# Self attention of a decoder layer: query rows transposed by VectorE and a trip through DRAM, last tile's turn and transfers in another order

## The edit

For tiles 2 to 31 the four TensorE transposes of the normalised rows are gone. VectorE transposes the rows in squares of 32 into `spare`, SyncE writes that to DRAM (256 KB) and reads it back with four transfers in turned order into `normed`, and ScalarE and VectorE split it from there, both after the exponential and the turning of the exponentials of the tile before it. The last tile's exponentials are turned by TensorE, as the first tile's are, without the trip through DRAM; the twelve weight blocks are turned three at a time behind each quarter of the last weighing. The factors of batches 1 to 3 are loaded in halves over six tiles, with their statistics on every second tile, and the weights of cross attention row by row in the three tiles before the last three; the first context rows are loaded once the last exponential and its turning no longer need their place.

```diff
         spare = sb("spare", [P, D])
+        normed_by_row = normed[:, :].rearrange("p (c a k) -> p a c k", a=QB, k=SQUARE)
+        n_squares = spare[:, :].rearrange("p (a c r) -> p a c r", a=QB, r=SQUARE)
+        raw_nT = normed[:, :].rearrange("p (i c r) -> p c i r", i=QB, r=SQUARE)
         raw = [prob[:, j, :] for j in range(NB)] + [out[:, :], x_add[:, :], spare[:, :]]
...
+        PIECES = NB // 2
+        SCALES_TO = 2 * (B - 1)
+        WEIGHTS_FROM = tiles - 3 - len(weights)
...
+                def move_n(t):
+                    sp.wait_ge(turned, t + 3)
+                    sp.dma_start(turned_n, spare[:, :]).then_inc(n_out, 16)
+                    sp.wait_ge(n_out, 16 * (t - 1))
+                    for a in range(QB):
+                        sp.dma_start(normed[a * SQUARE:(a + 1) * SQUARE, :].rearrange("k (i n) -> k i n", n=P),
+                                     turned_n[:, a * P:(a + 1) * P].rearrange("(i k) n -> k i n", k=SQUARE)).then_inc(n_in, 16)
+
+                def load_weight(w, r):
+                    sp.dma_start(scale[:, w, r, :], weights[w][r * P:(r + 1) * P, :]).then_inc(weights_in[w], 16)
...
-                for t in range(2):
-                    if t > 0:
+                def ask(t):
+                    if not (isinstance(t, int) and t == 0):
                         load_add(t)
                         store(t - 1)
                     load_norm(t + 3)
+                    move_n(t + 2)
                     move(t + 1)
-                    load_scale(t + 2)
-                with sp.Fori(0, tiles - 5) as t:
-                    load_add(t + 2)
-                    store(t + 1)
-                    load_norm(t + 5)
-                    move(t + 3)
+
+                load_add(0)
+                for t in range(SCALES_TO):
+                    ask(t)
+                    for j in range(t % 2 * PIECES, t % 2 * PIECES + PIECES):
+                        load_scale(t // 2 + 1, j)
+                with sp.Fori(0, WEIGHTS_FROM - SCALES_TO) as t:
+                    ask(t + SCALES_TO)
                 sp.wait_ge(scaled_to, NB * (tiles - S // P) + NB + 1)
-                for w, weight in enumerate(weights):
-                    sp.dma_start(scale[:, w, :, :], weight.rearrange("(r p) n -> p r n", p=P)).then_inc(weights_in[w], 16)
+                for t in range(WEIGHTS_FROM, tiles - 3):
+                    ask(t)
+                    for n in range((t - WEIGHTS_FROM) * DC, (t - WEIGHTS_FROM + 1) * DC):
+                        load_weight(n // DC, n % DC)
                 for t in (tiles - 3, tiles - 2, tiles - 1):
                     load_add(t)
                     store(t - 1)
-                    if t < tiles - 1:
+                    if t == tiles - 3:
+                        move_n(t + 2)
                         move(t + 1)
-                sp.wait_ge(p_out, 16 * (tiles - 1))
+                sp.wait_ge(exped, tiles + 2)
                 sp.dma_start(opening.rows[:, 0, 0:FULL, :],
                              context[0][0:FULL * P, :].rearrange("(r p) n -> p r n", p=P)).then_inc(rows_in, 16)
-                sp.wait_ge(pT_low, NB * tiles + NB)
+                sp.wait_ge(k_turned, T1C + 2 * NB)
                 sp.dma_start(opening.rows[:, 1, 0:FULL, :],
                              context[0][FULL * P:2 * FULL * P, :].rearrange("(r p) n -> p r n", p=P)).then_inc(next_rows_in, 16)
...
-                def turn_first_p(j):
+                def turn_end_p(t, j):
                     if j == 0:
-                        pe.wait_ge(exped, 3)
-                    if j >= len(first_ps):
-                        pe.wait_ge(pT_low, NB + j - len(first_ps) + 1)
+                        pe.wait_ge(exped, t + 3)
+                    if j >= len(end_ps):
+                        pe.wait_ge(pT_low, NB * (t + 1) + j - len(end_ps) + 1)
                     for n in range(KB):
-                        last = pe.transpose(first_ps[j % 2][:, n, :], prob[:, j, n * P:(n + 1) * P], ident[:, :])
+                        last = pe.transpose(end_ps[j % 2][:, n, :], prob[:, j, n * P:(n + 1) * P], ident[:, :])
                     last.then_inc(k_turned, 1)
...
                 def tile(t, ahead):
-                    first = isinstance(t, int) and t == 0
-                    for j in range(NB) if ahead >= 1 else ():
-                        if first and j == NB - 1:
-                            turn_first_p(0)
-                            turn_first_p(1)
+                    ends = isinstance(t, int) and t in (0, tiles - 1)
+                    for j in range(NB - 1) if ahead >= 1 else ():
                         score(t + 1, j)
-                    if ahead >= 2:
-                        turn(t + 2)
-                    for n in range(AHEAD) if ahead == 0 else ():
-                        turn_last(n)
+                    for j in range(2) if ends else ():
+                        turn_end_p(t, j)
+                    if ahead >= 1:
+                        score(t + 1, NB - 1)
                     for j in range(NB):
                         weigh(t, j)
-                        if first and j + 2 < NB:
-                            turn_first_p(j + 2)
-                        if ahead == 0 and AHEAD + j < GROUPS_W:
-                            turn_last(AHEAD + j)
+                        if ends and j + 2 < NB:
+                            turn_end_p(t, j + 2)
+                        for n in range(FULL) if ahead == 0 else ():
+                            turn_last(FULL * j + n)
                     for n in range(GROUPS_W, LAST_GROUPS) if ahead == 0 else ():
                         turn_last(n)
...
+                def high_moved_n(t):
+                    act.wait_ge(scored, NB * t)
+                    act.wait_ge(n_in, 16 * QB * (t - 1))
+                    act.activation(nT[0][:, :, :].rearrange("p c (i r) -> p c i r", r=SQUARE), raw_nT,
+                                   ACT.Copy).then_inc(nT_high, 1)
+
...
-                def high_first_p(j):
-                    act.wait_ge(k_turned, T1C + j + 1)
-                    act.activation(pT[0][:, j * KB:(j + 1) * KB, :], first_ps[j % 2], ACT.Copy).then_inc(pT_high, 1)
+                def high_end_p(t, j):
+                    if j == 0:
+                        act.wait_ge(weighed, t + 2)
+                    act.wait_ge(k_turned, T1C + (0 if t == 0 else NB) + j + 1)
+                    act.activation(pT[0][:, j * KB:(j + 1) * KB, :], end_ps[j % 2], ACT.Copy).then_inc(pT_high, 1)
...
                 def tile(t, ahead):
-                    for n in range(AHEAD) if ahead == 0 else ():
-                        high_last(n)
-                    if isinstance(t, int) and t == 0:
-                        high_first_p(0)
-                        high_first_p(1)
-                        high_n(t + 2)
-                        high_first_p(2)
-                        high_first_p(3)
-                    else:
-                        for j in range(NB):
+                    ends = isinstance(t, int) and t in (0, tiles - 1)
+                    for j in range(NB):
+                        if ends:
+                            high_end_p(t, j)
+                        else:
                             high_p(t, j)
-                        if ahead >= 2:
-                            high_n(t + 2)
-                    for n in range(AHEAD, LAST_GROUPS) if ahead == 0 else ():
+                        for n in range(FULL) if ahead == 0 and j >= 2 else ():
+                            high_last(FULL * (j - 2) + n)
+                    for n in range(2 * FULL, LAST_GROUPS) if ahead == 0 else ():
                         high_last(n)
                     if ahead >= 1:
                         exp(t + 1)
+                    if ahead >= 2:
+                        high_moved_n(t + 2)
 
...
                     dve.tensor_scalar_add(var[:, :], mean_var[:, 1:2], EPS).then_inc(stat, 1)
-                    dve.wait_ge(turned, t + 2)
+                    if isinstance(t, int) and t <= 2:
+                        dve.wait_ge(turned, t + 2)
+                    else:
+                        dve.wait_ge(nT_low, t)
                     dve.wait_ge(root, t + 3)
                     dve.tensor_scalar(normed[:, :], x_norm[:, :], mean_var[:, 0:1], rstd[:, 0:1],
                                       ALU.subtract, ALU.mult).then_inc(normal, 1)
 
+                def turn_n(t):
+                    dve.wait_ge(normal, t + 3)
+                    if isinstance(t, int) and t == 2:
+                        dve.wait_ge(v_low_pool, POOL_V)
+                    else:
+                        dve.wait_ge(n_out, 16 * (t - 2))
+                    dve.transpose(n_squares, normed_by_row).then_inc(turned, 1)
+
                 def low_n(t):
                     dve.wait_ge(nT_high, t + 1)
                     dve.tensor_tensor(nT[1][:, :, :], nT_ps[:, :, :], words(nT[0][:, :, :]), ALU.subtract).then_inc(nT_low, 1)
+
+                def low_moved_n(t):
```

(82 more changed lines are left out.)

## The computation

```python
def _L0_attn_ref(q, k, v, ...):        # q = layernorm(x): 4 x 1024 x 512; k, v: 1 x 2048 x 512
    step = s // 4
    scale = q[:, ::step].reshape(b, -1)           # 4 rows of q per batch: one factor per key
    qk = jnp.einsum('bsd,btd->bst', q, k)
    scaled_qk = qk * scale[:, None, :]
    softmax_qk = jax.nn.softmax(scaled_qk, axis=-1)
    return jnp.einsum('bst,btv->bsv', softmax_qk, v)
x = x + _L0_attn_ref(_layernorm(x), k, v, ...)
```

## The kernel as it stood

| | before |
|---|---|
| median of 3 runs | 3819.49 us |
| the profiled execution | 3817.16 us, span 3815.3 us |
| TensorE busy | 3730.7 us (98%) |
| VectorE, ScalarE, GpSimd busy | 63%, 38%, 44% |
| granted TensorE clock, mean | 0.993 |
| copy out to `turned_p`, 1024 KB | 3.8 us from issue to landing |
| copy back from `turned_p`, 256 KB each, four a tile | 4.6 us from issue to landing |

### Its profile

One profiled execution on the slowest core, in us unless ns is written; L12 is line 12 of the kernel. 1 busy time (PEld: TensorE's weight loads), 2 busy tenths in 40 slices (PEclk: granted clock), 3 DMA queues, 4 the chain that ended last, 5 costly groups with the idle time before them and its releaser, 6 DMA issues. The chain is left out here.

```text
span 3815.3 us, 62978 instructions
## 1 busy us (share of the span) xinstructions
PE 3730.7 (98%) x18664; PEld 2480.3 (65%) x18665; DVE 2386.6 (63%) x6129; ACT 1434.0 (38%) x1793; POOL 1687.6 (44%) x984
## 2 busy tenths in 40 slices
PE   8999999999988999999999999999999999999998
PEld 7888888788876544444444444454444777777886
DVE  6544444344466888888888888888888543434235
ACT  3222222222333455545555455545555221222332
POOL 2222222200023776677666766676665222312334
PEclk9999999999999999999999999999999999999999
DMA  6444444555565122222211222222211434327679
GB/s 203 125 128 131 134 121 121 162 199 187 180 196 180 36 58 58 58 56 58 58 29 34 58 58 59 58 56 58 48 31 40 157 123 138 111 89 257 213 279 340
DMA packets 245485, 446.75 MB, mean 117 GB/s; under 512 B 20024, under 2 KB 104536, under 8 KB 241244
## 3 DMA queue, kind: packets, MB, share of 16 engines
q1 hardware_dynamic: 215196, 366.37, 33.3%
q0 software_dynamic: 14752, 49.29, 3.6%
q10 hardware_dynamic: 15264, 27.79, 1.9%
HBM read 262.21 MB, written 181.17 MB: 116 GB/s over the span
## 5 line engine op out<-in xcount | busy, mean ns | idle before, releaser
L1165 DVE CUSTOM_DVE_ANT_0 xf_unread<-xa_mx_ps,mask_q 128x402 bf16<-128x402 f32 x1984 | 1033.7, 574 | 279.0 <-PE xa_mx_ps L1158 152.8
L1788 ACT ACTIVATE probs<-xa_scores 128x1024 f32<-128x1024 f32 (+1 forms) x416 | 417.5, 1024 | 417.6 <-PE xa_scores L1662 411.5
L1788 ACT ACTIVATE xa_probs<-xa_scores 128x1024 f32<-128x1024 f32 (+1 forms) x416 | 417.3, 1024 | 387.0 <-PE xa_scores L1662 387.0
L1662 PE MATMUL xa_scores<-mask_t,ident_b 128*128 128x512 bf16 (+1 forms) x1664 | 549.4, 388 | 0.0
L1623 POOL TENSOR_TENSOR xa_sums<-xa_sums,xa_probs 128x1024 f32<-128x1024 f32 x220 | 519.6, 2383 | 18.1 <-POOL xa_sums L1623 15.9
L1623 POOL TENSOR_TENSOR xa_sums<-xa_sums,probs 128x1024 f32<-128x1024 f32 x220 | 519.4, 2380 | 18.1 <-POOL xa_sums L1623 14.6
L1158 PE MATMUL xa_mx_ps<-xa_kp,queries 96*128 96x402 f32 x1024 | 364.7, 418 | 0.0
L1158 PE MATMUL xa_mx_ps<-xf_kp,queries 96*128 96x402 f32 x960 | 342.1, 418 | 0.0
L1656 PE MATMUL xa_scores<-queries,xf_kp 97*128 97x512 f32 (+1 forms) x832 | 284.7, 423 | 15.1 <-ACTq L1810 8.3
L1158 PEld LDWEIGHTS xa_mx_ps<-xa_kp,queries 96*128 96x128 f32 x1024 | 181.7, 189 | 169.4 <-DVE xf_maxima L1165 107.8
L1656 PE MATMUL xa_scores<-queries,xa_kp 97*128 97x512 f32 (+1 forms) x832 | 284.5, 423 | 1.8 <-ACT probs L1788 1.8
(11 more groups left out here) (418 smaller groups left out, 7258.4 us busy)
## 6 DMA issues: line engine op xcount, KB each, us to landing
turned_p<-rows SPq DMA_DIRECT2D x31, 1024.0 KB, 3.8
rows<-turned_p SPq DMA_DIRECT2D x124, 256.0 KB, 4.6
bridge_rows<-sorted_in SPq DMA_DIRECT2D x78, 256.0 KB, 3.3
sorted_out<-ex_made ACTq DMA_DIRECT2D x78, 256.0 KB, 4.3
queries<-qT_high SPq DMA_DIRECT2D x30, 512.0 KB
xf_kp<-kT_high SPq DMA_DIRECT2D x16, 800.5 KB, 11.8
xa_kp<-kT_high SPq DMA_DIRECT2D x16, 800.5 KB
rows<-in_ctx SPq DMA_DIRECT2D x16, 768.0 KB, 4.8
```

What stands on the lines that cost most here:

```text
L1165: return dve.tensor_tensor_reduce(out=unread[slot % 2][:, :], in0=scores[:, 0:MKEYS], in1=mask_q[:, half * QB + qt, MFIRST[kb]:MFIRST[kb] ...
L1662: last = pe.matmul(scores[pr][0:keys, jj, :], ident_b[0:keys, 0:keys], mask_t[0:keys, kt, queries], start=False, stop=True)
L1788: act.activation(prob[ring][pr][0:keys, :, :], scores[pr][0:keys, :, :], ACT.Exp, scale=SCALE).then_inc(exped, 1)
```

## A guess before measuring

The prediction took TensorE's queue to bound self attention. Transposes leaving it in 30 tiles gave 13 us and the last tile some 6 us, together 19 to 20 us less: 3799 us, range 3789 to 3809.

## On the chip

The edit hardly moved the run time (-0.37%).

The kernel after takes 3805.19 us (median of 6 runs, 3801.83 to 3808.22) against 3819.64 us for the kernel before (6 runs, 3815.13 to 3821.00): 0.9963 of its time, 95% interval 0.9951 to 0.9974, or 14.4 us less. The profiled execution took 3807.51 us (3805.7 us of span), where that of before took 3817.16 us.

The account below looks back on a forecast made before the run.

Parts of the forecast that it names:

- The loop: 30 tiles of self attention: four transposes leave TensorE's queue, 0.35 us plus about 0.08 us, 0.43 us a tile, 13 us in all.
- The trip through DRAM: Normalised rows, replacing the transposes: normalised at 516.73, back near 527.5, some 4 us spare against the exponential, no wait.
- The turning: First step of the rows' trip, on VectorE: a quarter of the 2.31 us turning, 0.6 us.
- The copy out: Step of the rows' trip, from SBUF to DRAM: 3.8 us.
- The copies back: Last step of the rows' trip: 1.7 us of issues and 4.6 us to land.
- The split: Rows after their trip: splitting ends by 532.6, TensorE asks near 535.3, almost 3 us spare.
- the late arrival: Rows' trip queues behind other transfers, over 7 us late; TensorE waits 1 us a tile, 3829 us; chance of slower 0.04.
- The last tile: End of self attention: 8.7 us less before the weighing, clock's 2.3 us back, turns 4 to 5 us; some 6 us remain.
- the turns that now stand between the matmuls of the last weighing: Last tile, TensorE: nine weight turns and two of exponentials, about 0.45 us each, cost 4 to 5 us.
- the sum of 19 to 20 us: Whole kernel: 13 us from the 30 tiles plus 6 us from the last tile, giving 3799 us.

## Afterwards

### Why the time fell as forecast, and what the sum missed

**The main cause.** TensorE is busy from matmul to matmul in self attention, so each piece of work that leaves its queue is time won. Four 128 x 128 transposes of the normalised rows left it in 30 tiles: measured between the sums that end the tiles, a tile took 22.13 us instead of 22.55, and the 29 tiles behind the first 11.9 us less. With four transposes put back on TensorE, and nothing else of the change undone, a tile took 22.55 us again and the kernel 3815.45 us instead of 3805.19. The second part of the gain is the last tile, 7.4 us shorter by its new order of work.

**The loop (forecast 0.43 us a tile, 13 us in 30 tiles).** Right in mechanism and nearly in size: 0.42 us a tile, and 11.9 us in the 29 tiles behind the first. The thirtieth set of transposes left the first tile, where TensorE waits for VectorE anyway, so it won nothing there.

**The trip through DRAM (forecast: the rows back 10.8 us after they are normalised, and no wait).** The total was right by luck: two terms were off and cancelled. The turning took 0.71 us (0.6 forecast). The copy out took 5.8 us (3.8, taken from the copy of the exponentials, which starts with nothing under way; this one is issued behind seven other transfers). The copies back landed in 1.9 us (4.6, taken from copies of 256 KB; these are 64 KB each). Together the rows were there 10.3 us after they were normalised, 2.4 us ahead of the end of ScalarE's exponential. The forecast gave some 4 us for this, but the times it used leave 2.1: the exponential ends where VectorE's turning begins, 507.02 + 22.55 = 529.57 us, against rows back at 527.5. The split was done some 2.6 us before TensorE could use it, where almost 3 were forecast. In the tiles between 100 and 700 us TensorE never waited over 0.08 us, so the late arrival that would have made the kernel slower, 3829 us, did not come. In the first tile, which the forecast did not look at, there was a wait: 1.09 us for VectorE's split, which stands behind the turning of the exponentials. The trip is not to blame for it, as the rows were back by 52 us and the wait ends at 63. The Trainium skill, in "VectorE: DVE Perf Modes", section "Rules for kernel authors", sends a 128 x 128 transpose to TensorE where PSUM will do as its destination. In this trace TensorE is the engine that bounds the stage, and the longer way round it was the cheaper one, by the 0.42 us a tile above; the measurement decides.

**The last tile (forecast about 6 us less; measured 7.4).** The mechanism was right: the last weighing started 2.17 us after the one before it instead of 10.85 us, 8.7 us less as forecast. The mis-sized term is that of the turns that now stand between the matmuls of the last weighing. The forecast charged eleven groups of four transposes, nine of weights and two of exponentials, at 0.45 us each, 4 to 5 us. But three of the nine stood there before, so only eight were added. From the first matmul of this weighing to the sum it was 14.85 us before and 16.13 us after (747.72 - 731.59). The lower clock behind the old gap was worth 2.2 us of the 14.85, shown by filling that gap with 48 transposes in the kernel before, which took the clock from 0.50 to 1.00 and the stretch to 12.66 us. So the eight added groups cost 16.13 - 12.66 = 3.5 us, 0.43 us each, the same as the group that left each tile of the loop: the price was right and the count was not. 8.7 + 2.2 - 3.5 gives the 7.4 us. With the last tile's old order put back into the kernel after, its length rose from 18.10 to 24.55 us.

**What the sum of 19 to 20 us left out.** The first tile's sum came 2.4 us later and tile 30 of 0 to 31 took 0.9 us longer. In the first tile TensorE waited 3.11 us for VectorE and then ran at the low clock; with 24 transposes, whose results nobody uses, in that gap the sum came 1.9 us earlier. Part of that loss may be chance: of the six profiles of the two kernels and four variants, the clock fell already at 33 us in three, and in those the wait ahead of the first weighing was 1.53 us or less and no fall followed. Compared among these alone, the first sum comes 0.6 to 0.8 us later with the changed first tile (61.22 us against 60.41 and 60.59). That part is the change's own: VectorE now splits the rows between its turning and the sum, 0.57 us. Whether the change also made the fall at 33 us rarer stays open.

Tile 30 took 21.96 us in the kernel before and 21.95 to 21.96 us in two variants with the changed loop (with the four transposes back, and with the first tile's gap filled). It took 22.88 us in the kernel after and 23.03 us in the variant with the old last tile. In these two the copy out of the exponentials took 5.46 us instead of 3.84, and TensorE waited 0.71 and 0.85 us for them. The new, earlier loads of the weights are not what delays it: no transfer moved data in the 2 us ahead of that copy. What falls into it in these two, and in none of the other four profiles, is a fetch of 16 KB by the instruction queue. That the fetch is the cause is likely by this, but no run moved it.

**The whole time.** Self attention became 16.0 us shorter and the median 14.4 us, with an interval of 4 to 5 us to either side. The profiled executions differ by only 9.6 us, as the part behind self attention took 3051.6 us in that of before and 3058.0 us after. The change leaves the program of that part as it was, and it took 3059.0 us in the run of the kernel before that has only the 48 transposes added, and 3057.9 and 3058.1 us in two variants of the kernel after (3078.6 in a third, in an execution of 3838.53 us where most others of that variant lie near 3815). So the 6.4 us look like a difference between executions and not like the change. The whole time is too coarse to share out the gain: the loop's transposes put back cost 10.3 us and the old last tile 11.2 us, 21.5 together where the change won 14.4. The sums within the traces give the shares. The forecast, 3799 us, was 6 us too low: 3 to 4 us by the forecast's gain against self attention's 16.0 us, the rest within what the part behind it varies. The measured median lay inside the range of 3789 to 3809 us.

### What to carry to other kernels

Where one engine is busy from end to end of a stage, price a change by what leaves that engine's queue, at the distance between the starts of its instructions, and check the replacement only for whether it arrives in time; here 10 us of transfers in place of 0.42 us of TensorE were a gain, because the rows are needed one tile later. Look at the first and the last tile by themselves, and count what stood there before: the one new wait for the rows, 1.09 us, came in the first tile, and three of the eleven turns in the last weighing were not new. A wait at the seam of two stages costs more than itself when the clock falls behind it, so fill it or bring work forward. Landmarks within the changed stage, as the sum that ends each tile, tell changes of 1 us, which the whole time, varying by 6 us elsewhere, can't.

### What the runs showed of the hardware that was not expected

- Transposes keep TensorE's clock up. With 48 of them in a gap of 5.7 us, and with 24 in one of 3.1 us, the granted clock stayed at 1.00, its 2.4 GHz level, where it fell to 0.50, the 1.2 GHz level, when the gaps were left idle. Each was one execution; for the long gap the clock fell in both profiles that left it idle (5.72 and 5.08 us), for the short one in both that left 2.67 us or more. The Trainium skill, in "TensorE: Matmul & The Clock Gate", section "Part 4: PE-mode transpose", says that a transpose does not count as busy time for the clock in the way a matmul does. By that rule the clock should have fallen with the filled gaps; these fp32 identity transposes show otherwise, and the measurement decides.
- The same wait can be followed by a fall of the clock or not. That of 1.41 us at about 33 us was followed by one in three executions and by none in three others, that of 3.3 us behind self attention by one in five of six. A fall at 33 us made the later wait shorter, so the two nearly cancel for the start of the first weighing: it lay within 0.3 us of the same moment in all six.
- What a copy of 256 KB from SBUF to DRAM takes depends on what is under way in its queue. In the first tile, with one transfer issued just ahead of it, it landed in 2.56 us. In the tile at 490 us, behind four copies of 256 KB and three more transfers, it took 5.8 us, longer than the 3.8 us of the 1024 KB one that has the queue to itself. In the three tiles where four pieces of the weights stand ahead of it as well, it took 6.9 to 7.3 us. No run took the other transfers away, so this is read from the order in the queue alone.
